# Five orders of issue and the places of the loads laid anew in a cross-attention and expert-FFN kernel

## The diff under test

The same units stand in all six lists, in another order, and some TensorE units write another PSUM bank. No operation, buffer or wait is added or taken away (a bank's new user waits for that bank's reader, as before). Batch entries 0 and 1 change most; from the middle of entry 2's scores to entry 3's maxima the orders are nearly the same. The lists of loads and stores in full, and the heads of those of TensorE and VectorE:

```diff
 PE_ORDER = """
-Ka:0.0@1 XT:0.0@4 XT:0.1@5 Ka:0.1@2 XT:0.2@6 XT:0.3@3 Kb:0.0@1 Kb:0.1@2 Qa:0.0@6 Qb:0.0@6 Qa:0.1@4 B:0.0@0
-Qb:0.1@4 Qa:0.2@5 B:0.1@0 Qb:0.2@5 Ka:0.2@7 B:0.2@0 Kb:0.2@7 Va:0.0@6 B:0.3@0 Vb:0.0@6 Va:0.1@5 B:0.4@0 Vb:0.1@5
...
-Ka:1.1@6 S:0.0@0 Vb:1.2@4 B:0.13@0 Va:1.3@7 Ka:1.2@4 B:0.14@0 Kb:1.1@6 Vb:1.3@7 B:0.15@0 XT:1.0@5 XT:1.1@6
-XT:1.2@7 Kb:1.2@4 S:0.1@0 S:0.2@2 Ka:1.3@5 S:0.3@6 Kb:1.3@5 S:0.4@2 S:0.5@0 PV:0.0@7 XT:1.3@6 S:0.6@4 S:0.7@0
...
+Ka:0.0@5 XT:0.0@1 XT:0.1@3 XT:0.2@7 XT:0.3@6 Ka:0.1@1 Kb:0.0@5 Kb:0.1@1 Qa:0.0@4 Qb:0.0@4 B:0.0@0 Qa:0.1@5
+Qb:0.1@5 B:0.1@0 Ka:0.2@7 Qa:0.2@6 Kb:0.2@7 B:0.2@0 Qb:0.2@6 Va:0.0@4 Vb:0.0@4 B:0.3@0 Va:0.1@5 Va:0.2@4 B:0.4@0
...
+Vb:1.2@4 Ka:1.1@7 B:0.13@0 Kb:1.1@7 S:0.0@4 Ka:1.2@6 B:0.14@0 Kb:1.2@6 Va:1.3@5 B:0.15@0 XT:1.0@4 XT:1.1@6
+XT:1.2@7 Vb:1.3@5 S:0.1@0 S:0.2@2 Ka:1.3@4 S:0.3@0 Kb:1.3@4 S:0.4@2 S:0.5@0 MT:0.1@7 PV:0.0@6 S:0.6@4 PV:0.1@6
...
 DVE_ORDER = """
-ST:0.0 ST:0.1 ST:0.2 BI:0.0 ST:0.3 MO:0.0 PKl:0.0 CTl:0.0 CTl:0.1 CTl:0.2 CTl:0.3 PQl:0.0 XTl:0.0 XTl:0.1
-XTl:0.2 XTl:0.3 Kl:0.0 Kl:0.1 Ql:0.0 MX:0.0 MX:0.1 Ql:0.1 MX:0.2 Ql:0.2 SL:0.0 MX:0.3 Kl:0.2 MX:0.4 ST:1.0
-MX:0.5 ST:1.1 MX:0.6 ST:1.2 ST:1.3 Kl:0.3 MX:0.7 NG:0.0 BOd:0.0 MX:0.8 MX:0.9 MO:1.0 MX:0.10 Ql:0.3 MX:0.11
...
+CTl:0.0 ST:0.0 ST:0.1 ST:0.2 ST:0.3 MO:0.0 CTl:0.1 PKl:0.0 BI:0.0 XTl:0.0 CTl:0.2 XTl:0.1 CTl:0.3 XTl:0.2
+PQl:0.0 XTl:0.3 Kl:0.0 Kl:0.1 Ql:0.0 MX:0.0 ST:1.0 ST:1.1 ST:1.2 MX:0.1 Ql:0.1 MX:0.2 ST:1.3 MX:0.3 Ql:0.2
+SL:0.0 Kl:0.2 MX:0.4 MX:0.5 MX:0.6 Kl:0.3 MX:0.7 NG:0.0 MO:1.0 MX:0.8 Ql:0.3 MX:0.9 BOd:0.0 MX:0.10 MX:0.11
...
 SP_ORDER = """
-LK:0.0 LX:0.0 LX:0.1 LX:0.2 LB:0.0 LX:0.3 LC:0.0 LC:0.1 LK:0.1 LC:0.2 LS:0.0 LI:0.0 LQ:0.0 LK:0.2 LC:0.3 LQ:0.1
-LQ:0.2 LQ:0.3 LV:0.0 LX:1.0 LK:0.3 LO:0.0 SKK:0.0 L1:0.0 SKQ:0.0 LC:1.0 LR:0.0 L2:0.0 SKK:0.1 LC:2.0 RD:0.0
-SKQ:0.1 RD:0.1 SKK:1.0 SKQ:1.0 SKQ:1.1 RD:1.0 SKK:1.1 LC:3.0 SO:0.0 SO:0.1 SO:0.2 SO:0.3 LX:2.0 RD:1.1 LX:3.0
-SKK:2.0 SKK:2.1 SKQ:2.0 SKQ:2.1 RD:2.0 SO:1.0 SO:1.1 RD:2.1 SO:1.2 SKK:3.0 SO:1.3 SKQ:3.0 RD:3.0 SKQ:3.1 SKK:3.1
+LX:0.0 LK:0.0 LC:0.0 LX:0.1 LX:0.2 LX:0.3 LK:0.1 LC:0.1 LC:0.2 LQ:0.0 LI:0.0 LC:0.3 LK:0.2 LB:0.0 LQ:0.1 LQ:0.2
+LK:0.3 LS:0.0 LV:0.0 LQ:0.3 LX:1.0 SKK:0.0 LO:0.0 LC:1.0 L2:0.0 LR:0.0 L1:0.0 RD:0.0 SKQ:0.0 SKK:0.1 SKQ:0.1
+RD:0.1 LC:2.0 SKQ:1.0 SKQ:1.1 SKK:1.0 RD:1.0 SKK:1.1 LC:3.0 SO:0.0 SO:0.1 SO:0.2 SO:0.3 LX:2.0 RD:1.1 LX:3.0
+SKK:2.0 SKQ:2.0 RD:2.0 SKK:2.1 SKQ:2.1 RD:2.1 SO:1.0 SKQ:3.0 SKK:3.0 RD:3.0 SO:1.1 SO:1.2 SO:1.3 SKK:3.1 SKQ:3.1
 RD:3.1 SO:2.0 SO:2.1 SO:2.2 SO:2.3 SO:3.0 SO:3.1 SO:3.2 SO:3.3
 """
```

More of the change, by code:

```diff
@@ L50 @@
[L50 to L53, removed]
-S:2.19@0 S:2.20@4 PV:2.8@7 S:2.21@2 S:2.22@0 DEN:2.1@6 PV:2.9@7 S:2.23@2 S:2.24@4 S:2.25@0 Qa:3.0@6 S:2.26@2
@@ new lines @@
+Vb:0.1@5 Vb:0.2@4 Va:0.3@6 B:0.5@0 Vb:0.3@6 Ka:0.3@7 B:0.6@0 Kb:0.3@7 Qa:0.3@5 B:0.7@0 BO:0.0@4 MT:0.0@7 B:0.8@0
+Qb:0.3@5 Va:1.0@6 B:0.9@0 Va:1.1@7 Ka:1.0@5 B:0.10@0 Vb:1.0@6 Kb:1.0@5 B:0.11@0 Vb:1.1@7 Va:1.2@4 B:0.12@0
+Vb:1.2@4 Ka:1.1@7 B:0.13@0 Kb:1.1@7 S:0.0@4 Ka:1.2@6 B:0.14@0 Kb:1.2@6 Va:1.3@5 B:0.15@0 XT:1.0@4 XT:1.1@6
+XT:1.2@7 Vb:1.3@5 S:0.1@0 S:0.2@2 Ka:1.3@4 S:0.3@0 Kb:1.3@4 S:0.4@2 S:0.5@0 MT:0.1@7 PV:0.0@6 S:0.6@4 PV:0.1@6
+S:0.7@0 S:0.8@2 S:0.9@4 XT:1.3@7 S:0.10@0 PV:0.2@6 PV:0.3@6 S:0.11@2 PV:0.4@4 S:0.12@0 S:0.13@2 S:0.14@6
@@ new lines @@
+DEN:0.0@5 PV:0.5@4 S:0.15@2 S:0.16@6 PV:0.6@4 S:0.17@2 Qa:1.0@5 S:0.18@0 S:0.19@6 PV:0.7@4 PV:0.8@2 S:0.20@0
+S:0.21@6 PV:0.9@2 DEN:0.1@3 S:0.22@6 Qb:1.0@5 S:0.23@6 S:0.24@0 PV:0.10@2 PV:0.11@2 Qa:1.1@4 S:0.25@6 B:1.0@0
+Qb:1.1@4 PV:0.12@7 DEN:0.2@6 S:0.26@2 S:0.27@4 Qa:1.2@6 B:1.1@0 Qb:1.2@6 S:0.28@4 PV:0.13@7 S:0.29@0 S:0.30@2
+Va:2.0@4 S:0.31@0 Vb:2.0@4 Va:2.1@5 Vb:2.1@5 B:1.2@0 PV:0.14@7 PV:0.15@7 DEN:0.3@6 Qa:1.3@7 B:1.3@0 Qb:1.3@7
+Va:2.2@6 B:1.4@0 OP:0.0@4 PO:0.0@4 B:1.5@0 OP:0.1@7 PO:0.1@7 B:1.6@0 OP:0.2@5 Vb:2.2@6 Ka:2.0@7 B:1.7@0 PO:0.2@5
@@ new lines @@
+OP:0.3@4 PO:0.3@4 T:0.0@3 Kb:2.0@7 T:0.1@6 B:1.8@0 Va:2.3@5 Vb:2.3@5 B:1.9@0 MT:1.0@4 Ka:2.1@6 T:0.2@4 Kb:2.1@6
+B:1.10@0 T:0.3@5 Ka:2.2@7 S:1.0@4 Kb:2.2@7 B:1.11@0 LG:0.0@4 W1a:0.0@5 S:1.1@2 W1a:0.1@0 W1b:0.0@5 W1a:0.2@1
+GT:0.0@4 W1b:0.1@0 GB:0.0@2 GB:0.1@3 W1a:0.3@6 W1b:0.2@1 GB:0.2@2 W1b:0.3@6 GB:0.3@7 B:1.12@0 W2a:0.0@4 S:1.2@6
+W2a:0.1@5 B:1.13@0 W2b:0.0@4 S:1.3@6 W2b:0.1@5 B:1.14@0 W2a:0.2@7 S:1.4@4 W2b:0.2@7 B:1.15@0 S:1.5@4 W2a:0.3@7
+PV:1.0@5 W2b:0.3@7 S:1.6@0 S:1.7@2 S:1.8@6 Ka:2.3@4 S:1.9@2 Kb:2.3@4 S:1.10@6 S:1.11@0 PV:1.1@5 MT:1.1@2
@@ new lines @@
+PV:1.2@5 DEN:1.0@3 PV:1.3@5 PV:1.4@6 S:1.12@2 S:1.13@4 S:1.14@0 PV:1.5@6 S:1.15@2 S:1.16@4 S:1.17@0 PV:1.6@6
+S:1.18@2 S:1.19@4 PV:1.7@6 PV:1.8@0 S:1.20@2 S:1.21@6 S:1.22@4 S:1.23@2 PV:1.9@0 DEN:1.1@1 S:1.24@4 S:1.25@6
+PV:1.10@0 PV:1.11@0 S:1.26@2 S:1.27@4 XT:2.0@1 Ka:3.0@7 PV:1.12@6 XT:2.1@2 S:1.28@4 XT:2.2@1 Kb:3.0@7 S:1.29@2
+S:1.30@0 S:1.31@4 PV:1.13@6 DEN:1.2@2 XT:2.3@0 PV:1.14@6 PV:1.15@6 Qa:2.0@1 Qb:2.0@1 Qa:2.1@4 DEN:1.3@5 B:2.0@0
+Qb:2.1@4 Qa:2.2@5 Qb:2.2@5 B:2.1@0 Qa:2.3@6 Qb:2.3@6 B:2.2@0 OP:1.0@4 PO:1.0@4 B:2.3@0 OP:1.1@5 PO:1.1@5
@@ new lines @@
+OP:1.2@4 PO:1.2@4 B:2.4@0 OP:1.3@6 Va:3.0@5 PO:1.3@6 B:2.5@0 Va:3.1@7 T:1.0@4 Vb:3.0@5 B:2.6@0 Vb:3.1@7 T:1.1@5
+Va:3.2@6 B:2.7@0 Vb:3.2@6 T:1.2@7 Ka:3.1@4 B:2.8@0 MT:2.0@6 T:1.3@5 Kb:3.1@4 Va:3.3@7 B:2.9@0 S:2.0@4 LG:1.0@6
+Vb:3.3@7 S:2.1@0 W1a:1.0@6 S:2.2@4 B:2.10@0 W1b:1.0@6 W1a:1.1@5 W1b:1.1@5 B:2.11@0 GT:1.0@4 W1a:1.2@6 GB:1.0@5
+GB:1.1@4 B:2.12@0 W1b:1.2@6 W1a:1.3@7 W1b:1.3@7 GB:1.2@5 GB:1.3@6 B:2.13@0 W2a:1.0@7 W2a:1.1@6 S:2.3@4 B:2.14@0
+W2b:1.0@7 W2b:1.1@6 S:2.4@0 PV:2.0@4 W2a:1.2@5 S:2.5@2 S:2.6@6 W2b:1.2@5 B:2.15@0 XT:3.0@7 W2a:1.3@6 W2b:1.3@6
@@ new lines @@
+S:2.7@2 XT:3.1@7 S:2.8@0 MT:2.1@6 PV:2.1@4 PV:2.2@4 PV:2.3@4 S:2.9@6 XT:3.2@1 S:2.10@4 S:2.11@2 DEN:2.0@7
+S:2.12@0 PV:2.4@4 S:2.13@6 S:2.14@2 XT:3.3@5 PV:2.5@4 S:2.15@6 S:2.16@2 S:2.17@0 PV:2.6@4 PV:2.7@4 S:2.18@2
+S:2.19@0 S:2.20@4 PV:2.8@7 S:2.21@2 S:2.22@0 DEN:2.1@6 PV:2.9@7 S:2.23@2 S:2.24@4 S:2.25@0 Qa:3.0@6 S:2.26@2
+Qb:3.0@6 S:2.27@4 B:3.0@0 PV:2.10@7 Qa:3.1@4 B:3.1@0 PV:2.11@7 DEN:2.2@5 Ka:3.2@7 B:3.2@0 Qb:3.1@4 Kb:3.2@7
+B:3.3@0 Qa:3.2@5 Qb:3.2@5 B:3.4@0 Ka:3.3@7 B:3.5@0 Kb:3.3@7 S:2.28@4 B:3.6@0 Qa:3.3@5 S:2.29@6 B:3.7@0 Qb:3.3@5
@@ new lines @@
+PV:2.12@6 S:2.30@2 MT:3.0@4 PV:2.13@6 S:2.31@4 B:3.8@0 PV:2.14@6 S:3.0@4 OP:2.0@7 B:3.9@0 S:3.1@4 PV:2.15@6
+S:3.2@4 B:3.10@0 OP:2.1@4 DEN:2.3@5 B:3.11@0 OP:2.2@5 PV:3.0@6 B:3.12@0 PO:2.0@7 PO:2.1@4 PO:2.2@5 B:3.13@0
+OP:2.3@7 PO:2.3@7 S:3.3@0 S:3.4@2 S:3.5@0 S:3.6@4 PV:3.1@6 S:3.7@0 S:3.8@4 PV:3.2@6 PV:3.3@6 B:3.14@0 S:3.9@4
+S:3.10@6 S:3.11@4 T:2.0@6 B:3.15@0 PV:3.4@4 T:2.1@5 PV:3.5@4 S:3.12@6 S:3.13@2 T:2.2@0 MT:3.1@5 T:2.3@1 S:3.14@6
+DEN:3.0@0 PV:3.6@4 S:3.15@2 S:3.16@6 S:3.17@0 PV:3.7@4 LG:2.0@7 S:3.18@0 S:3.19@2 S:3.20@4 PV:3.8@6 S:3.21@0
@@ new lines @@
+W1a:2.0@7 S:3.22@4 S:3.23@2 PV:3.9@6 DEN:3.1@0 PV:3.10@6 S:3.24@4 S:3.25@2 W1b:2.0@7 S:3.26@0 W1a:2.1@5 S:3.27@2
+W1b:2.1@5 GT:2.0@4 PV:3.11@6 DEN:3.2@7 PV:3.12@5 GB:2.0@1 GB:2.1@7 W1a:2.2@4 S:3.28@0 S:3.29@2 S:3.30@6
+W1b:2.2@4 PV:3.13@5 S:3.31@0 OP:3.0@2 GB:2.2@1 GB:2.3@6 PV:3.14@5 PV:3.15@5 DEN:3.3@4 OP:3.1@0 OP:3.2@3
+W2a:2.0@1 PO:3.0@2 PO:3.1@0 PO:3.2@3 OP:3.3@2 PO:3.3@2 W2a:2.1@7 W1a:2.3@3 W1b:2.3@3 W2a:2.2@0 T:3.0@3 T:3.1@6
+W2a:2.3@2 T:3.2@4 T:3.3@5 W2b:2.0@1 W2b:2.1@7 LG:3.0@1 W1a:3.0@6 W1b:3.0@6 W2b:2.2@0 W1a:3.1@3 W1a:3.2@5
@@ L69 @@
+GT:3.0@7 W1b:3.1@3 W2b:2.3@2 GB:3.0@6 GB:3.1@7 GB:3.2@4 GB:3.3@0 W1b:3.2@5 W1a:3.3@1 W1b:3.3@1 W2a:3.0@3
+W2a:3.1@6 W2a:3.2@1 W2a:3.3@2 W2b:3.0@3 W2b:3.1@6 W2b:3.2@1 W2b:3.3@2
 """
 ACT_ORDER = """
-PKh:0.0 CTh:0.0 CTh:0.1 PKh:0.1 PKs:0.1 CTh:0.2 NM:0.0 PQh:0.0 NM:0.1 NM:0.2 CTh:0.3 NM:0.3 XTh:0.0 PQh:0.1
-XTh:0.1 XTh:0.2 PQs:0.1 XTh:0.3 Kh:0.0 PKh:0.2 PQh:0.2 Kh:0.1 PKs:0.2 PQs:0.2 Qh:0.0 WVh:0.0 WVs:0.0 SM:0.0
-PKh:0.3 Qh:0.1 PKs:0.3 Qh:0.2 PQh:0.3 WOh:0.0 Kh:0.2 WOs:0.0 PQs:0.3 Vc:0.0 Vc:0.1 W1h:0.0 Kh:0.3 CTh:1.0
@@ L74 @@
[L74 to L92, removed]
-EX:3.15 EX:3.16 EX:3.17 EX:3.18 EX:3.19 EX:3.20 EX:3.21 CO:3.1 OH:3.0 GE:2.0 EX:3.22 EX:3.23 EX:3.24 EX:3.25
```

77 lines of the change are left out of this document (47 added, 30 removed).

## What the kernel has to compute

```python
# x, ctx: (32, 512, 512); 16 heads of 32; 8 experts of rank 64, top 2
def layer(x, ctx):
    h = layernorm(x)
    q = heads(h @ Wq.T + bq); k = heads(ctx @ Wk.T + bk); v = heads(ctx @ Wv.T + bv)
    p = softmax(einsum("bhqd,bhkd->bhqk", q, k) / sqrt(32))
    x = x + merge(einsum("bhqk,bhkd->bhqd", p, v)) @ Wo.T + bo
    y = layernorm(x)
    gates, idx = top_k(y @ Wg.T + bg, 2);  gates = softmax(gates)
    e = 2.0 * einsum("enr,edr->ned", gelu(einsum("nd,erd->enr", y, W1)), W2)
    return x + sum(gates * take(e, idx))
```

## Where the time went without the edit

| | |
|---|---|
| time, median of 3 (range) | 482.92 us (482.76 to 484.59) |
| the profiled execution's own time | 484.15 us |
| its span on the slowest core (spans of all cores) | 482.4 us (477.1 to 482.4) |
| mean granted TensorE clock of the cores | 0.990 to 0.998 |
| TensorE busy (share of the span) | 450.6 us (93%) |
| VectorE busy | 392.7 us (81%) |
| ScalarE busy | 288.4 us (60%) |
| GpSimd busy | 209.4 us (43%) |
| chain that ended last | PE 65%, DVE 17%, issue 5%, ACT 4%, DMA 4% |

### Its profile

The page is one execution under the profiler, slowest core; times in us unless marked ns, Lnnn a source line. Parts: engine busy times, 40 slices in busy tenths (PEclk is TensorE's granted clock), DMA queues, the critical chain, the costliest instruction groups (busy, mean ns, idle before and its releaser), DMA issues.

```text
span 482.4 us, 7389 instructions; the slowest of 8 cores (477.1 to 482.4 us)
## 1 busy us (share of the span) xinstructions
PE 450.6 (93%) x2676; PEld 174.7 (36%) x2676; DVE 392.7 (81%) x428; ACT 288.4 (60%) x396; POOL 209.4 (43%) x213
## 2 busy tenths in 40 slices
...
GB/s 182 241 263 164 210 156 45 1 45 22 67 1 66 48 106 45 115 134 37 66 61 71 2 2 24 21 82 29 61 39 97 3 2 2 1 1 0 45 11 121
DMA packets 30307, 32.43 MB, mean 67 GB/s; under 512 B 5424, under 2 KB 21936, under 8 KB 30272
## 3 DMA queue, kind: packets, MB, share of 16 engines
...
...
## 4 chain that ended last, share of the span: by engine, by line
PE 65%; DVE 17%; issue 5%; ACT 4%; DMA 4%; SPq 2%; POOL 2%; DVEq 0%; ACTq 0%; POOLq 0%
PE banks L892 14%; PE banks L893 13%; PE banks L894 13%; PE banks L1027 8%; PE banks L1017 8%; DVE shared L832 7%; DVE maxima L816 6%; PE banks L996 3%; DMA lower_tri<-lower 2%; ACT shared L634 2%; PE banks L1035 2%; PE banks L958 2%; PE banks L1050 2%; SPq L378 2%; DMA x_buf<-x 1%
## 5 line engine op out<-in xcount | busy, mean ns | idle before, releaser
L816 DVE TENSOR_REDUCE maxima<-banks 128x4 f32<-128x2048 f32 x64 | 146.4, 2287 | 19.2 <-PE banks L996 18.5
L634 ACT ACTIVATE shared<-banks 128x1024 f32<-128x1024 f32 x128 | 125.5, 1025 | 39.5 <-PE banks L1017 38.3
L832 DVE TENSOR_TENSOR shared<-shared 128x2048 f32<-128x2048 f32 x48 | 115.6, 2414 | 3.9 <-PE banks L1027 2.3
L1017 PE MATMUL banks<-q_stack,k_stack 97*128 97x512 f16 x256 | 69.4, 381 | 2.9 <-ACT shared L634 0.9
L1027 PE MATMUL banks<-shared,v_buf 128*32 128x512 f32 x512 | 65.6, 603 | 0.3 <-ACT shared L634 0.3
L492 POOL TENSOR_TENSOR o_buf<-den_blocks,o_buf 128x512 f32<-128x512 f32 x16 | 30.2, 1888 | 57.7 <-DVE den_blocks L845 56.3
L496 POOL TENSOR_TENSOR o_lo<-o_buf,o_hi 128x512 f16<-128x512 f32 x16 | 25.0, 1565 | 55.3 <-ACT o_hi L649 55.3
L454 POOL TENSOR_TENSOR ln_tmp<-ln_tmp,minus_half 128x2 f32<-128x2 f32 (+1 forms) x36 | 20.9, 581 | 48.1 <-DVE ln_tmp L718 46.1
L1017 PEld LDWEIGHTS banks<-q_stack,k_stack 97*128 97x128 f16 x256 | 20.3, 97 | 54.7 <-ACT shared L634 25.6
L892 PE MATMUL banks<-ctxT_hi,wk_hi 128*128 128x512 f16 x64 | 25.4, 396 | 14.1 <-DVE ctxT_lo L796 14.0
L996 PE MATMUL banks<-k_buf,q_buf 32*128 32x512 f16 x256 | 26.4, 390 | 6.2 <-DVE maxima L816 5.6
...
## 6 DMA issues: line engine op xcount, KB each, us to landing
...
```

What stands on the lines that cost most here:

```text
L634: act.activation(probs(s)[:, 2 * pr:2 * pr + 2, :], banks[:, bank:bank + 2, :], ACT.Exp, scale=EXP_SCALE).then_inc(exp_done.sem, 1)
L816: dve.tensor_reduce(maxima[:, HT * g:HT * g + HT, qt], banks[:, bank:bank + HT, :], AX_X, ALU.max)\
L832: dve.tensor_tensor(probs(TT * g), probs(TT * g), probs(n), ALU.add).then_inc(sum_s.sem, 1)
L1017: last = pe.matmul(banks[:, bank + j, :], k_stack[0:STACK + 1, h, P * kt:P * kt + P], q_stack[0:STACK + 1, h, :], start=True, stop=True)
```

## Expected

The prediction took TensorE to bound the kernel, busy 450.6 of 482.4 us. Its terms summed as 482.9 + 0.5 - 1.8 - 0.5 = 481.1 us, range 476.5 to 485.5.

## On the chip

Slower: a run takes 1.0% more time than it did.

The kernel with the change takes 488.09 us (median of 5, 487.21 to 488.27), the kernel before 482.92 us; the ratio is 1.0103, 95% interval 1.0073 to 1.0132. It is slower by about 5 us. The profiled execution took 487.21 us. In some executions, whatever the kernel, the cores of a die ran at a lower clock throughout and took up to 560 us; the ratios and the medians of the experiments leave those out.

The account below looks back on a forecast made before the run.

Parts of the forecast that it names:

- Start: Before 24 us: one context tile ahead of three x tiles and a weight piece moved ahead; 0.5 us lost.
- The row load: In 48 to 60 us: small row load ahead of twelve Q copies, output bias two maxima later; 1.8 us won.
- Packing in entries 0 and 1: In entries 0 and 1, where TensorE is nearly always busy: closer packing of its work; 0.5 us won.
- From 190 us on: In 330 to 420 us: VectorE busy 86.8 of 90 us, order hardly changed; at most 3.2 us there, counted as nothing.
- The three places of idle time: TensorE idle 14.2 us before 24 us, 2.2 us in 48 to 60 and 10.5 us in 330 to 420.
- The way to the slower side: Entry 0's queue: 36 copies and a 1 MB load crowd behind the first maxima; 486 us; chance of slower 0.22.

## Review

### Why the prediction was wrong

**The main cause of the 5 us.** The new orders behind 190 us. With the new lists only up to 190 us the kernel was 0.47% faster than before (ratio 0.9953), with them up to 235 us it was level (1.0009), up to 322 us 0.43% slower, and with all of them 1.00% slower. So the later part of the orders cost 7 us, good to about 2, and the first won 2. The 7 us have two parts.

- Every core became slower. On cores whose mean granted clock was 0.999 or more, the median span was 480.1 us with the new lists up to 190 us and 482.9 us with all of them: 2.8 us.
- The slowest core, which is the metric, also lost clock. Its span rose from 480.8 to 486.5 us (medians), so about half of the rise is lost clock. With all lists new its mean granted clock was 0.992 or lower in eight of nine executions, which amounts to two or three stretches of 3.4 us at half clock; with the new lists up to 190 us it was 0.995 or more in all seven. With all lists new, the median span was 482.9 us at a mean clock of 0.999 or more, 484.4 at about 0.996, 486.1 at 0.992 and 487.9 at 0.989, so each stretch costs 1.5 to 1.8 us.

The 2.8 us are no single wait. The traces give these places, as distances between the same two instructions on cores without a clock drop:

- entry 1's last scores, 0.8 to 2.0 us (38.4 to 39.6 us from exp 8 of entry 1 to the Q of entry 2, 37.6 before). VectorE does entry 2's moments one sum of 2.3 us later; on four of eight cores the last of GpSimd's small steps behind them runs into the next sum, and TensorE stands 1.8 us before entry 2's transposes. With the moments moved ahead again this wait was gone on all cores, but the stretch stayed at 38.3 us or more; what holds the rest was not tried;
- from entry 2's Q to its exp 20, 0.9 us (86.1 against 85.2); no row shows one wait for it, and which unit does it was not tried;
- from there to exp 8 of entry 3, up to 1.1 us, on four of eight cores (62.4 against 61.3): TensorE waits 0.9 to 1.6 us for the row of maxima, where it waited 0.5 us at most. On the one DMA queue twelve copies of K now stand between the copies of Q and this row. It was not tried alone;
- entry 3's last scores, 0.8 us (54.8 against 54.0). TensorE's wait for one of VectorE's sums grew from 1.2 to 1.9 us, and that sum took 3.28 us instead of 2.28 with a GpSimd subtraction beside it. That this is the whole of the 0.8 us was not tried;
- entry 3's gates, 0.8 us (41.5 against 40.7): their exp stood behind a gelu. Putting it in front gave back exactly this.

Together they are 3.3 to 5.6 us. Some 1.4 us go off for work that only moved behind exp 8 of entry 1, which leaves 1.9 to 4.2 us beside the 2.8 measured.

The clock drops stand in two new places. The one behind the wait at 220 us makes that stretch 29.7 us where it is 28.0 on a core with the same wait and no drop. The one at 419 us takes the place of one at 387 us, and costs 1.3 us or more (56.1 against 54.8) where the old one cost 0.9 (54.9 against 54.0); on one core it lasted 10.24 us and cost 4.5 (59.3 against 54.8). That core was the slowest of its execution. Why some cores drop and others with the same waits do not stays open.

**Start: 0.5 us lost, right.** It said that one context tile ahead of three x tiles and a weight piece ahead of the second context tile would delay the first work by half a microsecond. TensorE's first matmul started at 13.3 us before and 13.8 us after, medians of eight cores.

**The row load: 1.8 us won; the wait went, the size is not shown.** It said that putting the load ahead of twelve copies, and the bias two maxima later, would free most of the 2.2 us of idle time in 48 to 60 us. VectorE's wait of 3.00 us there is gone. But the 2.2 us were read from the slowest core; five of the eight cores did not wait for the rows at all. TensorE's idle time from 20 us to exp 8 of entry 1 was 0.8 to 3.5 us before and is 2.8 to 3.6 us after: the new lists draw the cores together instead of making each faster (exp 8 of entry 1 starts at 196.1 to 197.5 us, before at 195.1 to 199.6). The metric is the slowest of eight cores, so the kernel wins by the spread what it loses on the fast cores.

**Packing in entries 0 and 1: 0.5 us won, and this failed.** With the new lists up to 190 us, cores with a mean clock of 0.999 or more had a median span of 480.1 us, against 478.8 us in the kernel before beside it: 1.3 us slower. The sum for this part was 0.5 - 1.8 - 0.5 = -1.8 us, and -2.3 us were measured on the slowest core. That these agree is luck, since the gain came from the spread, which the sum did not have.

**From 190 us on: "nothing", and this failed most.** The step was that VectorE is busy 86.8 of 90 us in 330 to 420 us with nearly the same order, so that nothing changes there, and that where TensorE is nearly always busy the rest could only be won by packing. The ceiling on a gain was taken for the size of the effect. Where TensorE has no idle time there is little to win and much to lose: in 210 to 240 us it went from 0.2 us idle on the slowest core before to 2.4 us. The three places of idle time it named hold 26.9 of the 31.8 us, but loss does not need idle time to start from. In 330 to 420 us, counted as nothing, up to 1.1 us at the row of maxima and 0.8 us at entry 3's last scores were lost, and a clock drop on top. That drop had no term in the sum. The orders of VectorE and ScalarE in the diff should have been read for units of the critical chain (the moments behind a further sum, the gates' exp behind a gelu), each with the length of what was put ahead of it.

**The way to the slower side was another.** It feared that 36 stacking copies behind the first row of maxima would delay entry 0's first scores and end at 486 us. The second exp of entry 0 (exp 1) started at 82.4 us against 83.6 before, medians of eight cores. The first came later, 76.2 against 72.6 us, but its scores stand further back in TensorE's list, and on core 4 TensorE has no wait of 0.3 us or more between 61 and 179 us. The queue did hold TensorE in entry 3, as told above, by up to 1.1 us. The 486 us are near the measured time by luck.
